# Adding the causal mask in the VectorE instruction that takes the row maxima, instead of in a mask matmul

## The diff under test

The mask is no longer added in PSUM by a fourth matmul per score tile. It is kept in SBUF as a float32 tile [128, 512], zero but for its last 128 columns, and one VectorE instruction per score tile reads the scores from PSUM and the mask from SBUF, adds them, scales by -SCORE_SCALE, writes the result to `prob` in SBUF, and accumulates the minimum of each row into `exp_bias`. The separate instruction that scaled the maxima to the bias is gone. ScalarE's exponentials read `prob` in SBUF in place of PSUM. The next scores wait for the VectorE instructions (`max_done`), no longer for the exponentials, and the wait for the transposes two heads back moves from ScalarE to VectorE.

```diff
--- before.py
+++ after.py
@@ -48,7 +48,8 @@
 H_DOWN = 1.0 / 16.0
 QK_UP = 16.0
 SCORE_SCALE = float(HD) ** -0.5 / (QK_UP * QK_UP)
-MASKED = 32768.0
+MASKED = 2.0 ** 30
+NO_MINIMUM = 3.0e38
 
 
 
@@ -194,10 +195,7 @@
         ot_lo = sb("ot_lo", [P, 2, S], F16, att)
         cos = sb("cos", [P, S], F32, att)
         sin = sb("sin", [P, S], F32, att)
-        mask_f = sb("mask_f", [P, P], F32, att)
-        big_id = sb("big_id", [P, P], F16, att)
-        mask = sb("mask", [P, P], F16, att)
-        neg_max = sb("neg_max", [P, 2, TT], F32, att)
+        mask = sb("mask", [P, S], F32, att)
         exp_bias = sb("exp_bias", [P, 2, TT], F32, att)
         exp_sum = sb("exp_sum", [P, 2, TT], F32, att)
         inv_sum = sb("inv_sum", [P, 2, TT], F32, att)
@@ -226,7 +224,9 @@
         half_set = sem("half_set")
         y_zero = sem("y_zero")
         sc_cv = sem("sc_cv")
+        dve_passed = sem("dve_passed")
         mask_set = sem("mask_set")
+        mask_zero = sem("mask_zero")
         ln_stat = sem("ln_stat")
         ln_ve = sem("ln_ve")
         ln_rstd = sem("ln_rstd")
@@ -248,7 +248,6 @@
         rot_lo = sem("rot_lo")
         s_ps = sem("s_ps")
         max_done = sem("max_done")
-        bias_done = sem("bias_done")
         exp_done = sem("exp_done")
         inv_done = sem("inv_done")
         norm_done = sem("norm_done")
@@ -326,8 +325,10 @@
             load_w(2, 0)
             load_w(3, 1)
             load_x(1)
-            for t, src in ((cos, cos_t), (sin, sin_t), (mask_f, mask_in)):
+            for t, src in ((cos, cos_t), (sin, sin_t)):
                 sp.dma_start(t[:, :], src).then_inc(table_in, 16)
+            sp.wait_ge(mask_zero, 1)
+            sp.dma_start(mask[:, S - P:], mask_in).then_inc(table_in, 16)
             load_x(2)
             load_x(3)
             sp.dma_start(wo_scale[:, :, :], o_scales).then_inc(table_in, 16)
@@ -371,6 +372,7 @@
 
         @block.gpsimd
         def _(pool):
+            pool.memset(mask[:, 0:S - P], 0.0).then_inc(mask_zero, 1)
             pool.memset(minus_half[:, :], -0.5).then_inc(half_set, 1)
             pool.wait_ge(half_set, 1)
 
@@ -518,14 +520,12 @@
 
             def exps(n, hp):
 
-                act.wait_ge(bias_done, n + 1)
-                after(act, t_ps, (n - 1) * NG)
+                act.wait_ge(max_done, (n + 1) * TT)
                 for group in GROUPS:
                     for i in group:
-                        bank, col = S_AT[i]
                         w = (i + 1) * P
-                        act.activation(prob[:, hp, P_AT[i]:P_AT[i] + w], ps_s[:, bank, col:col + w], ACT.Exp,
-                                       bias=exp_bias[:, hp, i:i + 1], scale=SCORE_SCALE,
+                        act.activation(prob[:, hp, P_AT[i]:P_AT[i] + w], prob[:, hp, P_AT[i]:P_AT[i] + w], ACT.Exp,
+                                       bias=exp_bias[:, hp, i:i + 1], scale=-1.0,
                                        accum_out=exp_sum[:, hp, i:i + 1]).then_inc(exp_done, 1)
 
             def pt_high(n, g):
@@ -553,8 +553,6 @@
                 act.activation(x_hi[:, :, t * P:(t + 1) * P], bank.rearrange("p (k c) -> p k c", k=KT),
                                ACT.Copy, scale=X_UP).then_inc(m_xhi, 1)
 
-            act.wait_ge(const_in, 16)
-            act.activation(big_id[:, :], ident[:, :], ACT.Copy, scale=MASKED).then_inc(mask_set, 1)
             w_high(0)
             xt_high(0)
             for n in range(1, KT):
@@ -568,7 +566,7 @@
             xt_high(2)
             start_rope(2)
             act.wait_ge(table_in, 64)
-            act.activation(mask[:, :], mask_f[:, :], ACT.Copy, scale=-MASKED).then_inc(mask_set, 1)
+            act.mul(mask[:, S - P:], mask[:, S - P:], -MASKED).then_inc(mask_set, 1)
             act.mul(wo_scale[:, :, :], wo_scale[:, :, :], 1.0 / O_UP).then_inc(sc_cv, 1)
             start_piece(4)
             start_rope(3)
@@ -713,7 +711,7 @@
 
                 if g == 0:
                     pe.wait_ge(rot_lo, rope_index(U, f"Q{h}") + 1)
-                    after(pe, exp_done, n * TT)
+                    after(pe, max_done, n * TT)
                 for i in GROUPS[g]:
                     bank, col = S_AT[i]
                     w = (i + 1) * P
@@ -721,9 +719,7 @@
                     qh, ql = q_hi[:, h, i * P:(i + 1) * P], q_lo[:, h, i * P:(i + 1) * P]
                     pe.matmul(o, qh, k_hi[:, upar, 0:w], start=True, stop=False)
                     pe.matmul(o, qh, k_lo[:, upar, 0:w], start=False, stop=False)
-                    pe.matmul(o, ql, k_hi[:, upar, 0:w], start=False, stop=False)
-                    mm = pe.matmul(ps_s[:, bank, col + i * P:col + w], big_id[:, :], mask[:, :],
-                                   start=False, stop=True)
+                    mm = pe.matmul(o, ql, k_hi[:, upar, 0:w], start=False, stop=True)
                 mm.then_inc(s_ps, 1)
 
             def transposes(n, hp, g):
@@ -782,7 +778,6 @@
             start_piece(3)
             xt(2)
             start_piece(4)
-            pe.wait_ge(mask_set, 2)
             for g in range(NG):
                 scores(0, 0, 0, 0, g)
             xt(3)
@@ -1006,15 +1001,15 @@
 
             def maxima(n, hp, g):
                 dve.wait_ge(s_ps, n * NG + g + 1)
+                if g == 0:
+                    after(dve, t_ps, (n - 1) * NG)
+                dve.sem_inc(dve_passed)
                 for i in GROUPS[g]:
                     bank, col = S_AT[i]
-                    dve.tensor_reduce(neg_max[:, hp, i:i + 1], ps_s[:, bank, col:col + (i + 1) * P], AX, ALU.max,
-                                      negate=True).then_inc(max_done, 1)
-
-            def bias(n, hp):
-                dve.wait_ge(max_done, (n + 1) * TT)
-                after(dve, exp_done, (n - 1) * TT)
-                dve.tensor_scalar(exp_bias[:, hp, :], neg_max[:, hp, :], SCORE_SCALE, None, ALU.mult).then_inc(bias_done, 1)
+                    w = (i + 1) * P
+                    dve.tensor_tensor_reduce(prob[:, hp, P_AT[i]:P_AT[i] + w], ps_s[:, bank, col:col + w],
+                                             mask[:, S - w:], -SCORE_SCALE, NO_MINIMUM, ALU.add, ALU.min,
+                                             accum_out=exp_bias[:, hp, i:i + 1]).then_inc(max_done, 1)
 
             def invert(n, hp):
                 dve.wait_ge(exp_done, (n + 1) * TT)
@@ -1060,9 +1055,9 @@
             start_piece(4)
             norm_rows(3)
             start_rope(3)
+            dve.wait_ge(mask_set, 1)
             for g in range(NG):
                 maxima(0, 0, g)
-            bias(0, 0)
             w_low(4)
             xt_low(3)
             invert(0, 0)
@@ -1151,7 +1146,6 @@
                     if more:
                         maxima(n + 1, hp, 1)
                         maxima(n + 1, hp, 2)
-                        bias(n + 1, hp)
                     out_tile(h, 2)
                     pt_low(n, 1)
                     pt_low(n, 2)
```

## The program it belongs to

```python
scale = HD ** -0.5
causal = jnp.tril(jnp.ones((s, s), dtype=bool))
mask = jnp.where(causal, 0.0, -jnp.inf).astype(q.dtype)
scores = jnp.einsum('bhqd,bhkd->bhqk', q, k) * scale + mask[None, None]
attn = jax.nn.softmax(scores, axis=-1)
out = jnp.einsum('bhqk,bhkd->bhqd', attn, v)
...
x = x + _layernorm(_L0_attn_ref(_layernorm(x, axis=-1), ...), axis=-1)
x = x + _layernorm(_L0_ffn_ref(_layernorm(x, axis=-1), ...), axis=-1)
```

## The kernel as it stood

| | |
|---|---|
| time, median of 3 runs | 1677.62 us (1675.75 to 1682.42) |
| profiled execution: span | 1679.0 us |
| TensorE matmuls busy | 1605.5 us (96%) |
| VectorE busy | 1362.1 us (81%) |
| ScalarE busy | 963.5 us (57%) |
| GpSimd busy | 825.8 us (49%) |
| chain that ended last, by engine | PE 90%, DVE 5%, issue 2% |
| window of 400 us from 400: matmuls, VectorE, ScalarE, GpSimd | 393.87, 338.07, 256.92, 232.82 us |
| mask matmuls (line 725), window 400 to 1200 | 65.8 us in 300, 219 ns each |
| row maxima (line 1011), all | 224.8 us in 512 |

### Its profile

One profiled execution on the slowest core, in us unless ns is written; L12 is line 12 of the kernel. 1 busy time (PEld: TensorE's weight loads), 2 busy tenths in 40 slices (PEclk: granted clock), 3 DMA queues, 4 the chain that ended last, 5 costly groups with the idle time before them and its releaser, 6 DMA issues.

```text
span 1679.0 us, 36621 instructions
## 1 busy us (share of the span) xinstructions
PE 1605.5 (96%) x10592; PEld 930.3 (55%) x10592; DVE 1362.1 (81%) x2724; ACT 963.5 (57%) x2391; POOL 825.8 (49%) x961
## 2 busy tenths in 40 slices
PE   4799999999999999999999999999999996999998
PEld 2465555555555555555555555555555553444543
DVE  7788888888878887888788878887888889767744
ACT  3566666666666666666666666666666663322321
POOL 4466555555555555555555555555555552101100
PEclk9899999999999999999999999999999998899999
DMA  7105100000000000000000000000000000010100
GB/s 243 51 27 117 36 27 26 28 26 26 26 28 26 26 26 28 26 26 26 28 26 26 26 27 27 26 26 27 26 27 26 1 6 28 19 45 20 38 26 25
DMA packets 25964, 57.59 MB, mean 34 GB/s; under 512 B 2784, under 2 KB 4544, under 8 KB 25792
## 3 DMA queue, kind: packets, MB, share of 16 engines
q1 hardware_dynamic: 23328, 51.07, 9.5%
q0 software_dynamic: 2464, 4.23, 1.4%
HBM read 55.32 MB, written 4.19 MB: 35 GB/s over the span
## 4 chain that ended last, share of the span: by engine, by line
PE 90%; DVE 5%; issue 2%; DMA 1%; POOL 1%; ACT 1%; SPq 0%; DVEq 0%; POOLq 0%; ACTq 0%
PE ps_p L685 8%; PE ps_t L739 8%; PE ps_p L686 8%; PE ps_p L687 8%; PE ps_p L709 7%; PE ps_p L710 6%; PE ps_o L752 4%; PE ps_o L754 4%; PE ps_o L753 4%; PE ps_s L722 4%; PE ps_s L723 4%; PE ps_s L724 4%; PE ps_s L914 3%; PE ps_s L915 3%; PE ps_p L928 2%
## 5 line engine op out<-in xcount | busy, mean ns | idle before, releaser
L407 POOL TENSOR_SCALAR prob<-prob,inv_sum 128x512 f32<-128x512 f32 (+3 forms) x512 | 295.5, 577 | 550.8 <-DVE inv_sum L1021 516.2
L1005 DVE SCALAR_TENSOR_TENSOR y<-ps_p,wo_scale,y 128x512 f32<-128x512 f32 x512 | 371.6, 746 | 89.3 <-PE ps_p L710 80.5
L536 ACT ACTIVATE pt_hi<-ps_t 128x512 f16<-128x512 f32 (+3 forms) x512 | 199.2, 434 | 259.5 <-PE ps_t L739 259.4
L527 ACT ACTIVATE prob<-ps_s,exp_bias 128x512 f32<-128x512 f32 (+3 forms) x512 | 263.2, 529 | 32.7 <-DVE exp_bias L1017 32.6
L685 PE MATMUL ps_p<-x_hi,w_hi 128*128 128x512 f16 x640 | 245.0, 383 | 7.8 <-issue 3.4
L686 PE MATMUL ps_p<-x_lo,w_hi 128*128 128x512 f16 x640 | 244.3, 382 | 0.0
L687 PE MATMUL ps_p<-x_hi,w_lo 128*128 128x512 f16 x640 | 244.0, 381 | 0.0
L1011 DVE TENSOR_REDUCE neg_max<-ps_s 128x1 f32<-128x512 f32 (+3 forms) x512 | 224.8, 481 | 15.1 <-PE ps_s L725 12.7
L1027 DVE TENSOR_TENSOR pt_lo<-ps_t,pt_hi 128x512 f16<-128x512 f32 (+3 forms) x512 | 224.8, 481 | 0.2 <-ACT pt_hi L536 0.2
L397 POOL TENSOR_TENSOR rot<-rot,swap 128x512 f32<-128x512 f32 x160 | 203.8, 1274 | 15.2 <-DVE rot L983 1.4
L394 POOL TENSOR_TENSOR swap<-swap,sin 128x512 f32<-128x512 f32 x160 | 203.4, 1271 | 10.5 <-DMA wo_scale<-o_scales 3.1
(11 more groups left out here) (113 smaller groups left out, 3086.9 us busy)
## 6 DMA issues: line engine op xcount, KB each, us to landing
w_code<-w_codes SPq DMA_DIRECT2D x36, 384.0 KB, 3.1
w_scale<-w_scales SPq DMA_DIRECT2D x36, 384.0 KB, 3.9
o_code<-o_codes SPq DMA_DIRECT2D x35, 256.0 KB, 2.6
swap<-x SPq DMA_DIRECT2D x16, 256.0 KB, 2.6
out<-z SPq DMA_DIRECT2D x16, 256.0 KB, 2.0
ffn_w<-x SPq DMA_DIRECT2D x3, 1024.0 KB, 9.7
ffn_w<-gate_t POOLq DMA_DIRECT2D x1, 1376.0 KB, 10.2
ffn_w<-up_t POOLq DMA_DIRECT2D x1, 1376.0 KB, 15.8
```

What stands on the lines that cost most here:

```text
L407: pool.tensor_scalar(t, t, inv_sum[:, hp, i:i + 1], P_UP, ALU.mult, ALU.mult).then_inc(norm_done, 1)
L527: act.activation(prob[:, hp, P_AT[i]:P_AT[i] + w], ps_s[:, bank, col:col + w], ACT.Exp, bias=exp_bias[:, hp, i:i + 1], scale=SCORE_SCALE, ...
L1005: dve.scalar_tensor_tensor(tile, ps_p[:, bank, :], scale, tile, ALU.mult, ALU.add).then_inc(o_add, 1)
```

## On the chip

Run time stayed within half a per cent, down by 0.37%.

| | kernel before | changed kernel |
|---|---|---|
| time, median of 12 runs each | 1678.09 us (1675.75 to 1682.42) | 1673.11 us (1670.81 to 1674.45) |
| ratio, 95% interval | | 0.9963 (0.9954 to 0.9973) |
| profiled execution: span | 1679.0 us | 1671.4 us |

What follows compares the result with a forecast made beforehand. The prediction took VectorE's chain, with TensorE waiting on its additions, to bound the attention stage: 1677.6 + 12 for VectorE's longer work - 2 at loop boundaries, about 1688 us, range 1670 to 1710.

Steps and rivals of the forecast that it cites:

- the theory that TensorE's own work sets the pace: Strongest rival, attention stage: all 27 us of the mask matmuls come back, giving 1651 us; any faster result had chance 0.17.
- TensorE waits in every head for a PSUM bank that VectorE is still adding from: Ahead of each head's first projection piece, TensorE idles for VectorE's output additions, 0.49 us each, 56 times in 75 heads.
- All mask matmuls lie ahead of that wait: Between attention product and bank wait, removed matmuls only make TensorE arrive 0.2 us earlier and wait 0.2 us longer.
- The accumulated value: On VectorE's chain, delivering the accumulated value exposes 0.05 to 0.12 us a head, judged from ScalarE's separate 0.19 us read.
- 0.01 us for a longer instruction: On VectorE's chain, the successor of the 0.68 us 512-wide maximum takes as long as the 688 ns cosine multiplication: +0.01 us.
- The dropped bias instruction: On VectorE, it and the three narrower new instructions about cancel and lie mostly beside the path.
- The forecast's second alternative: Nearer rival: free accumulated value, attention product up to 0.2 us earlier in a quarter of heads, 1671 us; faster: 0.17.
- The 2 us at the loop boundaries: Gain of 2 us from removing mask matmuls, in the few heads at loop boundaries where TensorE is behind.

## Afterwards

### Why the prediction was wrong

The main cause of the 5 us: two of the four mask matmuls of a head stood ahead of O0, the first of the head's four output tiles, on TensorE. They held up the VectorE instruction that adds O0 to the output, by 0.06 us in three heads of four and 0.12 us in the fourth, and TensorE's next wait ends with the VectorE work behind that addition. With only those two left out the kernel before took 1671.27 us against 1678.59; with only the other two left out it took 1680.03 us, no difference (ratio 1.0008, 0.9998 to 1.0018). With all four left out and nothing added it took 1669.34 us. So the theory that TensorE's own work sets the pace, by which four mask matmuls (27 us) would have come back in full, is ruled out. Between the profiled executions, one of each kernel, the changed kernel gained 11.2 us in its ordinary heads; at the start and the turns of the program loop the new VectorE instruction and what goes with it lost 3 to 3.5 us (point 5). That leaves some 8 us, like the 7.6 us between these two executions; the medians lie 5.0 us apart, and single executions of one kernel scatter by 4 to 7 us.

1. **TensorE waits in every head for a PSUM bank that VectorE is still adding from.** Right. Ahead of the first projection piece it stood still for about 0.5 us a head before; in the changed kernel that wait grew from 27.6 to 36.6 us in 800 us, and another, ahead of the output tiles, from 10.5 to 27.2 us. Most of the removed matmuls' time turned into these waits.

2. **All mask matmuls lie ahead of that wait, so nothing but 2 us comes back, in heads at loop boundaries.** This step failed. The wait ends with VectorE's addition of O1, the second output tile, and the chain that leads to it was taken to be VectorE alone. It is joined by TensorE in the middle: the addition of O0 needs the output matmuls. The trace of the kernel before shows it in VectorE's timeline, at the subtraction that makes pt_lo, the low part of the transposed probabilities:

```profile
807.90 0.68 DVE L1027 TENSOR_TENSOR pt_lo<-ps_t,pt_hi 128x512 f16<-128x512 f32 x1
```

   The addition of O0 followed at 808.56, 0.66 us behind, while 512-wide VectorE instructions that wait for nothing start 0.60 us apart (the maxima at 807.30, this one at 807.90). Those 0.06 us, too short to be listed as a wait, were TensorE's lead. Two mask matmuls (0.11 us) less on TensorE closed the gap, and the addition then started 0.60 us behind pt_lo, held by VectorE. By these shifts 0.06 us in 96 heads and 0.12 us in 32 would be 9.6 us (an estimate); the run without those two mask matmuls was 7.3 us faster. Two more runs bear it out. With the 512-wide maximum moved behind both additions, so that VectorE came to the addition of O0 earlier, that addition still started 2.78 us into the head in the kernel before, held by TensorE, and fell from 2.73 to 2.66 us in the changed kernel, which VectorE had held. The 2 us at the loop boundaries did not come: without mask matmuls the heads there took 82.1 us, against about 81.8 with them.

   Median starts, counted from the head's first score matmul, in a head with one piece (Q1; read from the profiled executions):

   | us | before | changed | before, no masks of 3 and 2 | before, no masks of 1 and 0 |
   |---|---|---|---|---|
   | output matmul O0 on TensorE | 2.02 | 1.90 | 1.90 | 2.02 |
   | first pt_lo on VectorE | 2.12 | 2.13 | 2.12 | 2.12 |
   | addition of O0 on VectorE | 2.78 | 2.73 | 2.71 | 2.78 |
   | first projection piece | 4.33 | 4.27 | 4.25 | 4.33 |
   | whole head | 8.99 | 8.93 | 8.91 | 8.99 |

   From the first column to the second and third: the output matmul comes 0.12 us earlier, the addition 0.05 to 0.07, and about that (0.06 to 0.08) reaches the end of the head.

   The Trainium skill, TensorE: Matmul & The Clock Gate, section Back-to-back issue gap, gives 128/2.4 + 2.5 ns, so 56 ns, from one 128-column matmul to the next at the full clock, and 81 ns in a stream with a weight load ahead of each. The trace agrees with the first and not with the second: each mask matmul had a weight load of its own, and the matmul behind it started 0.055 to 0.056 us after it at a granted clock of 1.00.

3. **The accumulated value costs VectorE 0.05 to 0.12 us in each head; with 0.01 us for a longer instruction, 8 to 17 us in all.** This term was mis-sized, and it decided the sign: without it the forecast's sum would have been about 1676 us. It was carried over from ScalarE, whose read of 0.19 us keeps the next ScalarE instruction back by about 0.09 us. On VectorE the read is a record of 84 ns that starts together with the next instruction, and the main instruction (682 ns) is as long as the reduction that it replaced (681 ns). The next instruction starts 0.606 us behind the new one and 0.598 us behind the old one (most frequent values), so both terms together are about 0.01 us in an ordinary head. With the VectorE and ScalarE half of the change alone, the mask matmuls kept, the kernel took 1681.95 us against 1678.59 (ratio 1.0022, 1.001 to 1.0033), and from ot_lo, the low part of the attention product with which VectorE's work of a head begins, to the addition of O0 it took the same 1.87 us. What this half cost lies at the loop's start and turns (point 5). By the Trainium skill, VectorE: DVE Perf Modes, section Two Vector instructions with no wait between them, an instruction with an accumulator output is two instructions, the main one and the read; the trace agrees, with one read record behind each main one.

4. **The dropped bias instruction about cancels and lies beside the path.** Right in this order of work: the exponentials start 0.23 us earlier (5.19 in place of 5.42 us into the head), and the half of the change that holds it gives only 1.0 us in the 120 ordinary heads. The forecast's second alternative put the time at 1671 us, near the measured one: the accumulated value costs nothing, and the missing bias instruction gives up to 0.2 us in a quarter of the heads. Its first half came true, but its gain rested on the bias instruction (and left out the 2 us of step 2), and that is not the cause: with the new VectorE instruction and the bias gone, but the matmuls kept, nothing was gained. That its number was near is luck.

5. **What no step had: 3 to 3.5 us at the loop's start and turns.** In the seven heads there, the changed kernel took 85.3 us and the kernel before without its mask matmuls 82.1; with the mask matmuls put back in the changed kernel they took 85.4, and in the kernel before about 81.8 (its 83.4 less what one dip of the clock cost). That is most of the 3.4 us that the VectorE half cost. Between the changed kernel (1673.11 us) and the one with only the mask matmuls left out (1669.34 us) it stands against 1.6 us gained in the ordinary heads; in the profiled executions another 2.7 us lay behind the last head, where the granted clock was at 1.2 GHz for 13.7 us in the one and 3.4 us in the other. At all six turns the changed kernel's VectorE shows a gap between the two output additions, 0.08 to 0.42 us, with no releaser but "issue", as here, where the heads of the kernels without the new instruction have none above 0.06:

```profile
829.75 0.74 DVE L1000 SCALAR_TENSOR_TENSOR y<-ps_p,wo_scale,y 128x512 f32<-128x512 f32 x1
830.86 0.75 DVE L1000 SCALAR_TENSOR_TENSOR y<-ps_p,wo_scale,y 128x512 f32<-128x512 f32 x1 [0.37 <-issue]
```

   The six gaps add up to 1.3 us, so by themselves they are less than half of the loss. VectorE has three more records of work a head (3108 in place of 2724 in all); whether these are what it waits to receive behind the loop's branch was not tried, nor which part of the VectorE and ScalarE half costs the rest. The cause stays open. With the 512-wide maximum moved behind the two additions, VectorE of the changed kernel showed gaps without a releaser at all six turns too, 0.07 to 0.33 us each, but its seven heads took 80.7 us against 81.6 in the kernel before with the same move: in that order they cost nothing.

### What to carry to other kernels

In this kernel a removed instruction on a full engine was worth only what it shifted in the chain that ends at that engine's next wait. Look for the place where the other engine's chain takes something from it, and compare starts there with the spacing of instructions that wait for nothing, since a lead of 0.06 us is in no list of waits but in every one of 128 heads. Ask for each removed instruction on which side of that place it stands. And do not carry the cost of a side effect such as an accumulator read from one engine to another.

### What the runs showed of the hardware

- A VectorE instruction that reads float32 scores from PSUM and a mask from SBUF, adds, scales, writes 128x512 to SBUF and accumulates a minimum took 682 ns, against 681 ns for the plain reduction of the same scores; the read of its accumulator (84 ns) ran beside the next instruction, which started 0.01 us later than behind the plain reduction.
- ScalarE's exponential of 128x512 took 721 ns from SBUF and 688 ns from PSUM, its accumulator read 188 against 206 ns; it lay beside the path of the ordinary heads, which got no longer by it.
- Moving one 0.6 us instruction of VectorE by three places, with all work kept, cost 46.5 us: the time in which VectorE had been busy while TensorE's output tile was not ready was no longer used, and came back as waits in the second half of the head.
- TensorE's granted clock fell from 2.4 to 1.2 GHz for 3.4 us behind a gap of 1.9 to 2.0 us at one turn of the loop in three of the six kernels of the table, and such a head took 12.7 to 13.3 us in place of 11.6 to 11.9. At the other turns, with gaps of 1.5 to 2.0 us, it stayed at 2.4 GHz.
